# The last substitution of a delta-rule layer, shared between GpSimd and VectorE

**Profiler page.** The page is one execution under the profiler, slowest core; times in us unless marked ns, Lnnn a source line. Parts: engine busy times, 40 slices in busy tenths (PEclk is TensorE's granted clock), DMA queues, the critical chain, the costliest instruction groups (busy, mean ns, idle before and its releaser), DMA issues. The chain is left out here.

```text
span 901.0 us, 16306 instructions
## 1 busy us (share of the span) xinstructions
PE 776.9 (86%) x4818; PEld 618.0 (69%) x4818; DVE 651.2 (72%) x1270; ACT 508.2 (56%) x903; POOL 534.5 (59%) x1090
## 2 busy tenths in 40 slices
PE   5957879989998989898989898989898989296978
PEld 5535566868786868686868686868686868283458
DVE  4998488767776777677767776777676865957884
ACT  3767638474747475656565665666566653123552
POOL 4514668585858585858586767676777757820000
PEclk9987989999999999999999999999999999797979
DMA  3002231313131313222222222232323133600001
GB/s 121 26 0 60 37 82 20 100 30 90 34 83 35 82 35 82 38 79 40 77 44 72 47 70 55 62 58 59 58 59 62 35 62 125 168 2 0 1 1 47
DMA packets 119810, 50.38 MB, mean 56 GB/s; under 512 B 104672, under 2 KB 109024, under 8 KB 119392
## 3 DMA queue, kind: packets, MB, share of 16 engines
q1 hardware_dynamic: 119776, 49.96, 23.3%
HBM read 40.51 MB, written 9.44 MB: 55 GB/s over the span
## 5 line engine op out<-in xcount | busy, mean ns | idle before, releaser
L384 POOL TENSOR_TENSOR sub_t<-sub_a,sub_x 128x126 f32<-128x126 f32 (+22 forms) x496 | 180.1, 363 | 172.3 <-DMA sub_a<-scr_a 134.7
L764 DVE SCALAR_TENSOR_TENSOR arena<-bank,w_tap,arena 128x504 f32<-128x504 f32 (+2 forms) x384 | 254.4, 726 | 17.2 <-ACT arena L485 14.2
L386 POOL TENSOR_TENSOR sub_x<-sub_x,sub_t 128x126 f32<-128x126 f32 (+22 forms) x496 | 195.4, 394 | 38.9
L1018 PE MATMUL bank<-x_hi,w_split 128*128 128x512 f32 x512 | 192.2, 424 | 9.7 <-DVE p L812 5.2
L1018 PEld LDWEIGHTS bank<-x_hi,w_split 128*128 128x128 f32 x512 | 99.4, 194 | 48.2 <-DVE arena L764 12.6
L1018 PE MATMUL bank<-x_hi,wz_split 128*128 128x512 f32 x256 | 95.2, 436 | 30.4 <-DVE arena L764 30.4
L1162 PE MATMUL bank<-w_out,core 128*128 128x256 f32 x512 | 119.5, 382 | 1.6 <-DVE core L839 1.5
L485 ACT ACTIVATE arena<-bank,w_tap 128x512 f32<-128x512 f32 x128 | 85.9, 685 | 54.0 <-PE bank L1018 54.0
L1162 PEld LDWEIGHTS bank<-w_out,core 128*128 128x128 f32 x512 | 95.7, 190 | 16.6 <-DVE core L839 1.7
L521 ACT ACTIVATE z<-bank 128x512 f32<-128x512 f32 x64 | 36.6, 596 | 122.3 <-PE bank L1018 122.1
L1018 PE MATMUL bank<-x_lo,w_split 128*128 128x512 f32 x256 | 102.5, 400 | 0.0
(11 more groups left out here) (151 smaller groups left out, 1459.1 us busy)
## 6 DMA issues: line engine op xcount, KB each, us to landing
w_raw<-in_w_qkv SPq DMA_DIRECT2D x16, 512.0 KB, 4.6
sub_a<-scr_a SPq DMA_DIRECT2D x32, 256.0 KB, 3.8
w_out<-in_w_out SPq DMA_DIRECT2D x16, 257.0 KB, 4.2
wz_raw<-in_w_z SPq DMA_DIRECT2D x16, 256.0 KB, 3.6
sub_x<-in_eye SPq DMA_DIRECT2D x16, 256.0 KB, 2.9
scr_a<-a_diag SPq DMA_DIRECT2D x16, 256.0 KB, 3.4
scr_x<-sub_x SPq DMA_DIRECT2D x32, 128.0 KB, 2.9
xinv<-scr_x SPq DMA_DIRECT2D x64, 64.0 KB, 2.2
```

The costliest lines, as they stand in the source:

```text
L384: nc.gpsimd.tensor_tensor(sub_t[:, 0:c, 0:r], a_col, x_row, ALU.mult).then_inc(s_sub, 1)
L386: nc.gpsimd.tensor_tensor(sub_x[:, 0:c, s + 1:], sub_x[:, 0:c, s + 1:], sub_t[:, 0:c, 0:r], ALU.subtract).then_inc(s_sub, 1)
L764: ins = nc.vector.scalar_tensor_tensor(out, pre, w_tap[n.slot][:, blk * TAPS + tap:blk * TAPS + tap + 1], out, ALU.mult, ALU.add)
L1018: ins = mm(out, split[:, a, col(kc)], x[:, kc, x_cols], start=(k == 0), stop=(k == len(terms) - 1))
```

**Timings so far.**

| What | Value |
|---|---|
| Median of three runs | 899.61 us (898.99 to 900.15) |
| The profiled execution | 902.9 us, its span 901.0 us |
| Busy share of TensorE, VectorE, ScalarE, GpSimd | 86%, 72%, 56%, 59% |
| Mean granted TensorE clock | 0.951 |
| Last substitution on GpSimd | 746.32 to 780.02 us |
| TensorE idle ahead of the last solve's first product (787.18 us) | 7.10 us, ended by the load of xinv |
| VectorE, one 128x2 operation | 0.16 to 0.17 us |
| VectorE, a product of 32x128 and of 32x256 (p) | 0.27 and 0.42 us, a pair every 0.67 us |
| VectorE, one sum of 128x512 into attn | 0.69 us |
| VectorE, step from one operation to the next that needs it | 0.03 us beyond its length |
| The last sum of squares on GpSimd | 801.50 us, 2.35 us long |
| First residual of the tail on VectorE (L909) | 808.70 us |

**Computes.**

```python
# attention: causal convolution of q, k, v, SiLU, unit-length q and k; then for each token
state = state * g_t
delta = b_t * (v_t - k_t @ state)
state = state + outer(k_t, delta)
o_t = q_t @ state
...
core = core * rsqrt(mean(core * core) + EPS) * (1 + norm_w) * silu(z)
x = x + core @ W_out.T
# cross attention on the normalised x (q), with k = v = ctx
attn = softmax(q.T @ ctx / sqrt(256), axis=1)
x = x + (attn @ v, over the channels)
# feed-forward on the normalised x
def absmean_quant(w):
    scale = mean(abs(w))
    return sign(w) * (abs(w) >= 0.7 * scale)
h = gelu(x @ absmean_quant(w1).T + b1)
x = x + h @ absmean_quant(w2).T + b2
```

**Patch.** In the last step GpSimd makes columns 0 to 10 of the substitution and VectorE columns 11 to 30; VectorE's sums of step 14 into attn are put between these columns, and its p products of step 15 behind them. The absolute sums of w1 and w2 go from VectorE to ScalarE, with the sum taken as the operation runs, and the quantisation goes from VectorE to GpSimd, in three operations instead of two. The load of w1 waits for an earlier semaphore, and w1 and w2 count on semaphores of their own.

```diff
@@ -32,6 +32,7 @@
 SUBS = 2 * (HALF - 1)
 HH = NV // 2
 EARLY = 4
+HAND = 11
 NCONST = 4 * P + HALF + 2
 
 
@@ -221,7 +222,7 @@
         s_nw = sem("s_nw")
         s_sqs = sem("s_sqs")
         s_op, s_opa = sem("s_op"), sem("s_opa")
-        s_ff, s_tl = sem("s_ff"), sem("s_tl")
+        s_ff, s_tl = [sem(f"s_ff{i}") for i in range(2)], sem("s_tl")
         s_sst, s_rst, s_x1 = sem("s_sst"), sem("s_rst"), sem("s_x1")
         s_wt, s_wts, s_wtq = sem("s_wt"), sem("s_wts"), sem("s_wtq")
 
@@ -293,10 +294,10 @@
 
             def tail_loads():
 
-                sp.wait_ge(s_p, 16 * NK)
-                sp.dma_start(w1, io["w1"]).then_inc(s_ff, 16)
+                sp.wait_ge(s_kqn, 2 * NK)
+                sp.dma_start(w1, io["w1"]).then_inc(s_ff[0], 16)
                 sp.wait_ge(s_silu, UNITS * NK)
-                sp.dma_start(w2, io["w2"]).then_inc(s_ff, 16)
+                sp.dma_start(w2, io["w2"]).then_inc(s_ff[1], 16)
                 sp.dma_start(xres[:], io["x"].rearrange("(t p) d -> p t d", p=P)).then_inc(s_tl, 16)
                 sp.dma_start(ctxT[:], io["ctxT"]).then_inc(s_tl, 16)
                 sp.wait_ge(s_cz, 2)
@@ -375,7 +376,7 @@
             def substitute(n):
 
                 pool.wait_ge(s_ain, n.lin(48, 48))
-                for s in range(HALF - 1):
+                for s in range(HAND if n.last() else HALF - 1):
                     c, r = s // 2 + 1, HALF - 1 - s
                     a_col = sub_a[:, s:s + 1, s + 1:].broadcast_to([P, c, r])
                     x_row = sub_x[:, 0:c, s:s + 1].broadcast_to([P, c, r])
@@ -401,6 +402,8 @@
                     split(n.next())
                 substitute(n)
                 if before is not None:
+                    if n.last():
+                        pool.wait_ge(s_sub, SUBS * NK)
                     sum_squares(before)
 
             def sum_squares(n):
@@ -418,7 +421,20 @@
                                         upto.unsqueeze(1).broadcast_to([P, HH, HALF]), ALU.mult).then_inc(s_gtri, 1)
             pool.wait_ge(s_zero, 5)
             schedule(pool, period)
+
+            def ternary(i):
+                w = (w1, w2)[i].rearrange("p a b -> p (a b)")
+                out = (w1q.rearrange("p k f -> p (k f)"), w2q[:].rearrange("p f d -> p (f d)"))[i]
+                pool.wait_ge(s_wt, 2 + 3 * i)
+                nc.gpsimd.tensor_scalar(wtmp, w, wsum[:, 4 + i:5 + i], None, ALU.is_le).then_inc(s_wt, 1)
+                pool.wait_ge(s_wt, 3 + 3 * i)
+                nc.gpsimd.tensor_scalar(w, w, wsum[:, 2 + i:3 + i], None, ALU.is_ge).then_inc(s_wt, 1)
+                pool.wait_ge(s_wt, 4 + 3 * i)
+                nc.gpsimd.tensor_tensor(out, w, wtmp, ALU.subtract).then_inc(s_wt, 1)
+
+            ternary(0)
             sum_squares(Step(NK - 1))
+            ternary(1)
 
 
         @block.scalar
@@ -607,6 +623,12 @@
             tap3(Step(0), 1)
             schedule(act, period)
             copy_values(Step(NK - 1), range(4))
+            act.wait_ge(s_kq, NK)
+            for i, w in enumerate((w1, w2)):
+                act.wait_ge(s_ff[i], 16)
+                if i:
+                    act.wait_ge(s_wts, 1)
+                nc.scalar.activation(wtmp, w.rearrange("p a b -> p (a b)"), ACT.Abs, accum_out=wsum[:, i:i + 1]).then_inc(s_wts, 1)
             for u in range(4):
                 silu_z(Step(NK - 1), u)
             copy_first(Step(NK - 1))
@@ -725,27 +747,33 @@
                 for h in range(2):
                     nc.vector.memset(ctx0[(1 - h) * SEQ:(2 - h) * SEQ, h], 0.0).then_inc(s_cz, 1)
 
-                dve.wait_ge(s_ff, 16 * 2)
-                tops = [w.rearrange("p a b -> p (a b)") for w in (w1, w2)]
-                for i, w in enumerate(tops):
-                    if i:
-                        dve.wait_ge(s_wts, i)
-                    nc.vector.scalar_tensor_tensor(wtmp, w, -1.0, w, ALU.mult, ALU.max).then_inc(s_wt, 1)
-                    dve.wait_ge(s_wt, i + 1)
-                    nc.vector.tensor_reduce(wsum[:, i:i + 1], wtmp, AX_X, ALU.add).then_inc(s_wts, 1)
-                dve.wait_ge(s_wts, 2)
                 dve.wait_ge(s_wtq, 2)
                 nc.vector.tensor_scalar(wsum[:, 2:4], kq1[:, 0:2], 1.0 / (D * FF), 0.7, ALU.mult, ALU.mult).then_inc(s_wt, 1)
-                dve.wait_ge(s_wt, 3)
+                dve.wait_ge(s_wt, 1)
                 nc.vector.tensor_scalar(wsum[:, 4:6], wsum[:, 2:4], -1.0, None, ALU.mult).then_inc(s_wt, 1)
 
-            def ternary(i):
-                w = (w1, w2)[i].rearrange("p a b -> p (a b)")
-                out = (w1q.rearrange("p k f -> p (k f)"), w2q[:].rearrange("p f d -> p (f d)"))[i]
-                dve.wait_ge(s_wt, 4 + 2 * i)
-                nc.vector.tensor_scalar(wtmp, w, wsum[:, 4 + i:5 + i], None, ALU.is_le).then_inc(s_wt, 1)
-                dve.wait_ge(s_wt, 5 + 2 * i)
-                nc.vector.scalar_tensor_tensor(out, w, wsum[:, 2 + i:3 + i], wtmp, ALU.is_ge, ALU.subtract).then_inc(s_wt, 1)
+            def substitute(n, subs):
+
+                for s in subs:
+                    c, r = s // 2 + 1, HALF - 1 - s
+                    a_col = sub_a[:, s:s + 1, s + 1:].broadcast_to([P, c, r])
+                    x_row = sub_x[:, 0:c, s:s + 1].broadcast_to([P, c, r])
+                    dve.wait_ge(s_sub, n.lin(SUBS, 2 * s))
+                    nc.vector.tensor_tensor(sub_t[:, 0:c, 0:r], a_col, x_row, ALU.mult).then_inc(s_sub, 1)
+                    dve.wait_ge(s_sub, n.lin(SUBS, 2 * s + 1))
+                    nc.vector.tensor_tensor(sub_x[:, 0:c, s + 1:], sub_x[:, 0:c, s + 1:], sub_t[:, 0:c, 0:r],
+                                            ALU.subtract).then_inc(s_sub, 1)
+
+            def final_substitution(n):
+
+                substitute(n, range(HAND, 21))
+                add_out(Step(NK - 2), (0,))
+                substitute(n, range(21, 25))
+                add_out(Step(NK - 2), (1,))
+                substitute(n, range(25, HALF - 1))
+                add_out(Step(NK - 2), (2, 3))
+                for r in range(REP):
+                    p_blocks(n, r, range(QB))
 
             conv_dst = [qk[:, 0], qk[:, 1], v_acc[:, 0], v_acc[:, 1]]
 
@@ -873,7 +901,10 @@
                 split_z(n)
                 if not n.last():
                     convolve(n.next(), 0)
-                if before is not None:
+                if n.last():
+                    gate_output(before, 0)
+                    gate_output(before, 1)
+                elif before is not None:
                     gate_output(before, 0)
                     p_blocks(n, 0, (0, 1, 2))
                     gate_output(before, 1)
@@ -886,11 +917,9 @@
 
             convolve(Step(0), 0)
             schedule(dve, period)
-            add_out(Step(NK - 2))
+            final_substitution(Step(NK - 1))
             thresholds()
-            ternary(0)
             right_side(Step(NK - 1))
-            ternary(1)
             for r in range(REP):
                 gate_output(Step(NK - 1), r)
 
@@ -1149,7 +1178,7 @@
                     if final:
                         pe.wait_ge(s_core, n.lin(4, 4))
                         if u >= 2:
-                            pe.wait_ge(s_wt, 3)
+                            pe.wait_ge(s_wt, 1)
                     elif u >= 2:
                         pe.wait_ge(s_opa, n.lin(4, 4 + u - 1))
                     else:
@@ -1247,7 +1276,7 @@
                 mix(b)
             transpose_rows(xq, s_xn3, s_tr2)
             pe.wait_ge(s_xl2, 4)
-            pe.wait_ge(s_wt, 6)
+            pe.wait_ge(s_wt, 8)
             for u in range(FF // P * TH):
                 h, f = u // (FF // P), u % (FF // P)
                 if u >= 4:
```

**Outcome.** Change in run time: +1.3%.

The changed kernel takes 910.46 us (median of four runs, 908.6 to 912.95) against 899.3 us for the kernel before (median of four runs, 897.65 to 900.15): a ratio of 1.0128, with a 95% interval of 1.0105 to 1.015. It is slower, by some 11 us.

A forecast was written before the change was run, and what follows sets the result against it. The last step's solve waits for the inverse to be stored and reloaded, then the chain runs through VectorE and TensorE to the end. 899.6 + 2.5 (later solve) + 3.5 (tail) = 905.6 us, range 900.3 to 911.5.

The forecast's parts named there:

- The gain on the substitution: Last step: VectorE's forty operations, 11 us, plus two sums of 0.69 us, end the substitution near 768, 12 us earlier.
- The prediction's reason why nothing of the gain arrives: SyncE issues in order: the store of sub_x stands behind ctx loads that wait for VectorE's two memsets, now later.
- the price of the queue: Last step, SyncE: store issued later and behind 1 MB still moving; solve 1 to 3.5 us later, 2.5 likeliest.
- the 0.8 of the sum: Memsets done at 779.4, then 1.33 us to issue the ctx loads: store out at 780.8 instead of 780.04.
- The tail: GpSimd's second quantisation beside VectorE's residual and normalisation, on the path: costs 2 to 8 us, 3.5 likeliest.
- the bound that was scaled from a two-input sum: GpSimd's second quantisation: three instructions on 2048 elements, at most 4.8 us each, since 1024 took 2.4.
- The premise that each waits for the other's whole instruction: VectorE and GpSimd side by side: read from L748's 4.31 us beside GpSimd's additions, 2.35 us without.
- The way out that was named: Not slower if ctx loads do not hold the store and the tail's short VectorE operations slip past GpSimd: 900.0 us.
- the two terms: The later solve, 2.5 us, and the tail's waiting for GpSimd, 3.5 us, added to 899.6 us.

**Why the prediction was right in its direction and short in its sizes.**

The main cause of the 11 us by which the changed kernel is slower (910.5 against 899.3 us) is two waits that the change made, each of some 5 us in the measured time. First, the store of the finished inverse stands behind 1 MB of ctx loads in SyncE's queue: with these loads alone put behind the store, the kernel took 905.5 us instead of 910.5. Second, GpSimd's quantisation of w2 runs beside VectorE's residual, which waits for it: with that quantisation alone back on VectorE, the kernel took 905.1 us. With both edits together it took 0.999 times the kernel before (900.9 against 901.7 us).

- **The gain on the substitution was forecast at 12 us, and so was its loss.** VectorE's forty operations with two sums in between took 12.8 us from the hand-over, where the prediction had 12.4, and the inverse was ready 10.9 us earlier than before. Not all of this is VectorE's speed, which was the prediction's only reason: in the kernel before, two of GpSimd's subtractions took 4.43 and 2.38 us instead of 0.39 and 0.34, ending as VectorE's absolute values of w1 and w2 ended, and the last substitution took 33.7 us where the one of step 14 took 27.8. The change also moved the sums of these values to ScalarE; no run separates the two. The prediction's reason why nothing of the gain arrives held: the ctx loads ahead of the store wait for VectorE's memsets, and these come behind 16 products. From the hand-over to the end of the second memset it took 23.6 us against the 23.7 that were summed up. With the wait and the loads moved behind the store, TensorE's last solve, which needs the inverse, started 15.7 us earlier than in the changed kernel, counted in each trace from the right side of step 14, which lies ahead of everything that the change touches, and the time fell to 902.3 us.
- **The step that failed most for the solve is the price of the queue.** The prediction put the solve 1 to 3.5 us later, 2.5 likeliest; in the traces, counted from the same point, it is 5.4 us later. The store's issue was 1.3 us late, near the 0.8 of the sum. The rest, 4.1 us, is the transfer: two stores of 128 KB landed 6.9 us after their issue behind the ctx loads, and 2.9 us without them in front. The sum should have taken the whole time of the 1 MB, 6.0 us from issue to landing, less the 1.4 us until the store followed, which is 4.6 us; its likeliest value left 1.7 us for it.
- **The tail was mis-sized in the same way.** The prediction put 2 to 8 us, 3.5 likeliest, on VectorE waiting for GpSimd's instructions of at most 4.8 us. The stretch from the first residual to the first maximum of cross attention grew from 13.3 to 20.7 us, by 7.3 us: within the range, and twice the likeliest value. GpSimd's one-input comparisons took 5.44 us each, above the bound that was scaled from a two-input sum, and two of the residuals took 3.57 and 4.67 us instead of 0.45. The two of GpSimd's instructions that began beside the residuals each stretched one of them, by 3.1 and 4.2 us, where the likeliest value is less than one such instruction. The premise that each waits for the other's whole instruction does not come out of its row: VectorE's quantisation took 4.31 us instead of 2.35, a wait of 2.0 us, beside GpSimd's additions of 2.4 us each.
- **About 2.3 us come back in two other stretches.** From the solve to the first residual the changed kernel took 20.3 us, before 21.5 us, at a granted TensorE clock of 0.76 instead of 0.55 in the first 6 us. From the first maximum of cross attention to the end it took 77.9 us, before 79.0 us, at a granted clock of 0.91 instead of 0.83 in the first 20 us. The prediction had no term for this, and why the clock stood higher was not isolated.
- **The way out that was named did not happen.** For a time of 900.0 us the ctx loads would have had to let the store pass and the residuals to slip past GpSimd; the store was held and two residuals were stretched.

The predicted 905.6 us was 5 us short, and the measured time lies near the upper end of its range of 900.3 to 911.5. That it lies no further off is in part luck: the two terms together were 6.7 us too small, and the 2.3 us that came back had no term. On the contention the Trainium skill, page "SBUF — State Buffer", section "Who interferes with whom", says that a VectorE instruction with two SBUF inputs contends with a GpSimd instruction that reads SBUF; its section "SBUF: two separate sides" says that the one that starts first has the shared ports for its whole instruction. The trace agrees with the first: the residual has two SBUF inputs and took 4.67 us beside GpSimd's subtraction, while BATCH_NORM_AGGREGATE, which has one, began right behind the starts of GpSimd's comparison and subtraction (810.23 and 815.44 us, behind 809.91 and 815.43) and took 0.18 us as it did elsewhere. On the queue the page "DMA: Bandwidth & Descriptors" of the Trainium skill, section "Queues, rings and completion order", says that each DMA engine takes the descriptors of a ring in their order; the 6.9 us behind the ctx loads against 2.9 us ahead of them agree, though transfers that merely share the engines' rate could show the same.

**What to carry to other kernels.**

A result that is ready early is worth nothing until the queue that carries it on comes to it: before a producer is made faster, read what stands ahead of its store in the issuing engine's order, what that waits for, and how many bytes it puts in front. Work that is moved to GpSimd to relieve VectorE must not run beside VectorE operations that have two SBUF inputs and lie on the critical path; price it by each of GpSimd's long instructions that will begin beside them, for here two of these cost 7.3 us. With the store moved ahead of the wait for the memsets and both quantisations back on VectorE, the rest of the change (VectorE's share of the substitution and the absolute sums on ScalarE) made the kernel 0.6% faster (892.4 us) instead of 1.3% slower. And before a chain is moved off an engine, look for what stretches it there: two subtractions that ran beside VectorE's absolute sums made up some 6 us of the old substitution.

**What the runs showed of the hardware.**

GpSimd's comparison of 128x2048 values with one number per partition, one tensor input, took 5.44 to 5.45 us, and its subtraction of two tensors of that size 4.49 to 4.53 us: the operation with fewer inputs was the slower one.

VectorE did not wait for the end that the trace reports for GpSimd's comparisons. The residual that began at 810.33 and took 3.57 us, with 0.45 us of work, was let go at 813.45, 3.54 us after the comparison had begun at 809.91 and 1.9 us before its reported end; with SyncE's store moved ahead of its wait for the memsets the figure is the same 3.5 us (804.12 + 1.32 - 0.45 less 801.46). Beside the subtraction a residual was let go 4.33 us after the subtraction's begin, close to its 4.49 us. The wait beside the comparison differs from the whole-instruction wait that the Trainium skill's page "SBUF — State Buffer", section "SBUF: two separate sides", states; the Trainium skill's page "Perfetto Trace Analysis", section "GPSIMD Engine Instruction", advises against trusting GpSimd's reported spans, and no run here tells an early release from a late reported end.
